# Attention over routed experts: 64-wide TensorE blocks, a new order in the cycle, and score maxima in two instructions

**Profiler page.** How to read it: one execution, slowest core, us unless ns; L and a number is a source line. 1 busy time by engine, 2 the same in 40 slices (tenths; PEclk the granted TensorE clock), 3 DMA queues, 4 the chain that set the end, 5 groups by cost and what they waited for, 6 DMA issues and landing times.

```text
span 1086.7 us, 25715 instructions
## 1 busy us (share of the span) xinstructions
PE 1056.1 (97%) x8148; PEld 820.1 (75%) x8148; DVE 813.4 (75%) x1956; ACT 859.7 (79%) x2949; POOL 672.6 (62%) x767
## 2 busy tenths in 40 slices
PE   3799999999999999999999999999999999999998
PEld 2577877878777787777878777777777878787786
DVE  6788687777877778687777877778687777867652
ACT  2388788797887878788797887878788797887875
POOL 2176667565756657667565766657667575766655
PEclk8699999999999999999999999999999999999999
DMA  5000000000000000000000000000000000000000
GB/s 192 0 2 2 7 2 0 5 0 5 0 0 5 0 5 0 5 0 0 5 0 5 0 0 5 0 5 0 5 0 0 5 1 6 1 2 6 2 6 6
DMA packets 9493, 7.78 MB, mean 7 GB/s; under 512 B 1896, under 2 KB 8176, under 8 KB 9456
## 3 DMA queue, kind: packets, MB, share of 16 engines
q1 hardware_dynamic: 9024, 7.04, 1.9%
q10 hardware_dynamic: 432, 0.26, 0.1%
HBM read 5.20 MB, written 2.10 MB: 7 GB/s over the span
## 4 chain that ended last, share of the span: by engine, by line
PE 96%; DVE 1%; ACT 1%; issue 1%; DMA 0%; POOL 0%; DVEq 0%; POOLq 0%; ACTq 0%
PE ps_s L878 23%; PE ps_v L902 22%; PE ps_t L890 22%; PE ps_m L861 6%; PE ps_m L919 5%; PE ps_v L867 5%; PE ps_m L862 5%; PE ps_v L808 1%; PE ps_m L808 1%; PE ps_v L837 1%; ACT prob L365 1%; PE ps_m L911 1%; PE ps_m L818 1%; PE ps_m L819 1%; PE ps_m L822 1%
## 5 line engine op out<-in xcount | busy, mean ns | idle before, releaser
L230 POOL TENSOR_TENSOR prob<-prob,fac 128x512 f32<-128x512 f32 x512 | 516.7, 1041 | 301.3 <-DVE fac L660 301.2
L365 ACT ACTIVATE prob<-ps_s,negmax 128x256 f32<-128x256 f32 x1024 | 473.0, 494 | 69.6 <-DVE negmax L648 69.5
L648 DVE TENSOR_REDUCE negmax<-ps_s 128x4 f32<-128x1024 f32 x256 | 304.1, 1218 | 43.4 <-PE ps_s L878 43.4
L371 ACT ACTIVATE probT<-ps_t 128x512 f32<-128x512 f32 x512 | 285.5, 628 | 19.3 <-PE ps_t L890 14.2
L890 PE MATMUL ps_t<-ident,prob 128*128 128x128 f32 x2048 | 275.8, 276 | 0.3 <-ACT probT L371 0.3
L878 PE MATMUL ps_s<-k_m,q_m 64*128 64x256 f32 x2048 | 259.2, 392 | 4.4 <-ACT prob L365 3.3
L890 PEld LDWEIGHTS ps_t<-ident,prob 128*128 128x128 f32 x2048 | 227.0, 141 | 30.5 <-issue 1.6
L902 PE MATMUL ps_v<-probT,v_m 128*64 128x256 f32 x2048 | 249.3, 385 | 0.2 <-DVE o_m L666 0.2
L878 PEld LDWEIGHTS ps_s<-k_m,q_m 64*128 64x128 f32 x2048 | 188.8, 188 | 71.7 <-ACT prob L365 35.1
L365 ACT ACTIVATION_READ_ACCUMULATOR prob<-ps_s,negmax 128x1 f32 x1024 | 231.9, 226 | 0.0
L902 PEld LDWEIGHTS ps_v<-probT,v_m 128*64 128x64 f32 x2048 | 135.6, 136 | 78.6 <-issue 20.4
(11 more groups left out here) (128 smaller groups left out, 854.0 us busy)
## 6 DMA issues: line engine op xcount, KB each, us to landing
out<-xs SPq DMA_DIRECT2D x16, 128.0 KB, 1.8
xs<-in_x SPq DMA_DIRECT2D x1, 640.0 KB, 10.0
q_w<-in_qW SPq DMA_DIRECT2D x1, 512.0 KB, 5.9
k_w<-in_kW SPq DMA_DIRECT2D x1, 512.0 KB, 6.8
v_w<-in_vW SPq DMA_DIRECT2D x1, 512.0 KB, 7.6
v_b<-in_vb SPq DMA_DIRECT2D x1, 512.0 KB, 8.4
o_w<-in_oW SPq DMA_DIRECT2D x1, 512.0 KB, 8.9
w_gates<-in_W ACTq DMA_DIRECT2D x1, 256.0 KB, 2.9
```

The costliest lines, as they stand in the source:

```text
L230: pool.tensor_tensor(pr, pr, bc(fac[:, u * 4 + 2 * h:u * 4 + 2 * h + 2], T), ALU.mult).then_inc(s["scaled_ready"], 1)
L365: act.activation(prob[u][:, c * T:(c + 1) * T], ps_s[r][:, c * T:(c + 1) * T], ACT.Exp, bias=negmax[:, u * 4 + c:u * 4 + c + 1], accum_out ...
L371: act.activation(probT[2 * (p % 2) + r][:, h * 512:(h + 1) * 512], ps_t[h][:, :], ACT.Copy).then_inc(s["pT_ready"], 1)
L648: dve.tensor_reduce(negmax[:, u * 4:u * 4 + 4], ps_s[r][:, :].rearrange("p (c k) -> p c k", c=4), AX.X, ALU.max, negate=True).then_inc(s[" ...
```

**Timings so far.**

- median of 3 runs: 1088.93 us
- the profiled execution, time / span: 1088.57 us / 1086.7 us
- PE busy: 1056.1 us (97%), 8148 matmuls
- PEld busy: 820.1 us (75%)
- ACT busy: 859.7 us (79%)
- DVE busy: 813.4 us (75%)
- POOL busy: 672.6 us (62%)
- chain that ended last: PE 96%, DVE 1%, ACT 1%, issue 1%
- granted clock: 0.987 of full speed over the span

**Reference program.**

```python
h = layernorm(x @ rW1.T + rb1) * ln_g + ln_b           # router
probs = softmax(relu(h) @ rW2.T + rb2)
gates = top-2 of probs, normalised to sum 1
for each of the 8 experts:                             # x: (B, 256, 128), 16 heads of 8
    q, k, v = x @ qw.T + qb, x @ kw.T + kb, x @ vw.T + vb
    p = softmax(q k^T / sqrt(8))
    acc += ((p @ v) @ ow.T + ob) * gate[expert]
```

**Change tried.** Every full 128x128 matmul is issued as two matmuls of 64 stationary columns (`product`), and each 128x128 transpose as two transposes of 64 rows, the two row halves going to two PSUM banks. TensorE's order becomes one stretch with row blocks (transposes of rank 0, scores, transposes of rank 1) and one with column blocks (v, small products, q and k, p @ v). The transposes now belong to pair n-3 and p @ v to pair n-4. ScalarE moves a rank's transposes out of PSUM in one instruction of 1024 columns; k's way out of PSUM goes to VectorE; the order v, q, k replaces q, v there. The maxima of a rank are taken in two instructions of 512 columns. Small products use `ps_m` in place of `ps_v` and move to other cycles.

```diff
-            def to_sbuf(n, p, r, h):
-                act.wait_ge(s["pT_ps"], 4 * n + 2 * r + h + 1)
-                act.activation(probT[2 * (p % 2) + r][:, h * 512:(h + 1) * 512], ps_t[h][:, :], ACT.Copy).then_inc(s["pT_ready"], 1)
+            def to_sbuf(n, p, r):
+                act.wait_ge(s["pT_ps"], 2 * n + r + 1)
+                dst = probT[2 * (p % 2) + r][:, :].rearrange("p (i o q) -> p o i q", o=2, q=64)
+                act.activation(dst, ps_tt[:, :].rearrange("p (o i q) -> p o i q", o=2, q=64),
+                               ACT.Copy).then_inc(s["pT_ready"], 1)
...
@@ ScalarE, cycle @@
+                if exists(n - 3):
+                    to_sbuf(n - 3, (p - 3) % PAIRS, 0)
...
+                exp(n, p, 0, 0)
...
+                for c in range(1, 4):
+                    exp(n, p, 0, c)
+                if exists(n - 3):
+                    to_sbuf(n - 3, (p - 3) % PAIRS, 1)
                 for c in range(4):
                     exp(n, p, 1, c)
...
@@ VectorE @@
+            def k_evac(n, p):
+                dve.tensor_scalar(k_m[p % 2][:, :], ps_m[:, T:2 * T], SCALE, k_b[:, p:p + 1], ALU.mult,
+                                  ALU.add).then_inc(s["k_ready"], 1)
...
-                dve.tensor_reduce(negmax[:, u * 4:u * 4 + 4], ps_s[r][:, :].rearrange("p (c k) -> p c k", c=4), AX.X,
-                                  ALU.max, negate=True).then_inc(s["negmax_ready"], 1)
+                for h in range(2):
+                    dve.tensor_reduce(negmax[:, u * 4 + 2 * h:u * 4 + 2 * h + 2],
+                                      ps_s[r][:, h * 512:(h + 1) * 512].rearrange("p (c k) -> p c k", c=2), AX.X,
+                                      ALU.max, negate=True).then_inc(s["negmax_ready"], 1)
...
@@ VectorE, cycle @@
-                if exists(n - 4):
-                    masked(n - 4, b if p >= 4 else b - 1)
+                if exists(n - 5):
+                    masked(n - 5, b if p >= 5 else b - 1)
...
                 maxes(n, p, 0)
                 maxes(n, p, 1)
...
                 if exists(n + 1):
+                    v_evac(n + 1, (p + 1) % PAIRS)
                     q_evac(n + 1, (p + 1) % PAIRS, b if p + 1 < PAIRS else b + 1)
+                    k_evac(n + 1, (p + 1) % PAIRS)
...
@@ TensorE @@
+            HALVES = (0, 64)
+            def product(dst, left, right, start=True, stop=True):
+                for o in HALVES:
+                    last = pe.matmul(dst[o:o + 64, :], left[:, o:o + 64], right, start=start, stop=stop,
+                                     skip_group_check=not (start and stop))
+                return last
...
             def qk_proj(p, bank=ps_m):
-                pe.matmul(bank[:, 0:T], q_w[:, p * 128:(p + 1) * 128], x_cur[:, :], start=True, stop=True)
-                pe.matmul(bank[:, T:2 * T], k_w[:, p * 128:(p + 1) * 128], x_cur[:, :], start=True,
-                          stop=True).then_inc(s["qk_ps"], 1)
+                product(bank[:, 0:T], q_w[:, p * 128:(p + 1) * 128], x_cur[:, :])
+                product(bank[:, T:2 * T], k_w[:, p * 128:(p + 1) * 128], x_cur[:, :]).then_inc(s["qk_ps"], 1)
...
             def scores(n, p):
...
                     for j in range(2):
+                        if r == 1 and j == 1 and exists(n - 3):
+                            keys_wait(n - 3, 1)
...
+            def keys_wait(n, r):
+                pe.wait_ge(s["scaled_ready"], 4 * n + 2 * r + 2)
+                if r == 1 or exists(n - 1):
+                    pe.wait_ge(s["pT_ready"], 2 * n + r)
             def to_keys(n, p, r):
-                for h in range(2):
-                    pe.wait_ge(s["scaled_ready"], 4 * n + 2 * r + h + 1)
-                    if r == 1 or exists(n - 1):
-                        pe.wait_ge(s["pT_ready"], 4 * n + 2 * r + h - 1)
-                    for j in range(2):
-                        for c in range(2):
-                            last = pe.transpose(ps_t[h][:, c * T + j * 128:c * T + (j + 1) * 128],
-                                                prob[2 * (p % 4) + r][:, h * 512 + j * T + c * 128:h * 512 + j * T + (c + 1) * 128],
-                                                ident[:, :])
-                    last.then_inc(s["pT_ps"], 1)
+                for i in range(8):
+                    h, c, j = i // 4, i // 2 % 2, i % 2
+                    for o in HALVES:
+                        last = pe.transpose(ps_t[o // 64][:, i * 64:(i + 1) * 64],
+                                            prob[2 * (p % 4) + r][o:o + 64, h * 512 + j * T + c * 128:h * 512 + j * T + (c + 1) * 128],
+                                            ident[o:o + 64, o:o + 64])
+                last.then_inc(s["pT_ps"], 1)
             def values(n, p, v_done):
                 pe.wait_ge(s["v_ready"], v_done)
                 for r in range(2):
-                    pe.wait_ge(s["pT_ready"], 4 * n + 2 * r + 2)
+                    pe.wait_ge(s["pT_ready"], 2 * n + r + 1)
                     for c in range(2):
+                        if r == 1 and c == 1 and exists(n + 4):
+                            keys_wait(n + 2, 0)
...
@@ TensorE, cycle: the new order @@
+                if exists(n - 3):
...
+                    to_keys(n - 3, (p - 3) % PAIRS, 0)
                 scores(n, p)
+                if exists(n - 3):
+                    to_keys(n - 3, (p - 3) % PAIRS, 1)
+                if exists(n + 1):
+                    ps_m_free(b, p, q2, q1)
...
+                if exists(n + 1):
...
+                    ps_v_emptied(n)
+                    v_proj((p + 1) % PAIRS)
+                    small_m_free(p, q2, q1)
+                    qk_proj((p + 1) % PAIRS)
...
+                    values(n - 4, (p - 4) % PAIRS, n + 2 if exists(n + 1) else n + 1)
```

More of the change, by code:

```diff
@@ L138, in xlstm_moe_attention @@
         ps_s = [ps(f"ps_s{i}", [128, 1024]) for i in range(2)]
-        ps_t = [ps(f"ps_t{i}", [128, 512]) for i in range(2)]
+        ps_tt = ps("ps_t", [128, 1024])
+        ps_t = [ps_tt[:, i * 512:(i + 1) * 512] for i in range(2)]
         ps_v = ps("ps_v", [128, 512])
         ps_m = ps("ps_m", [128, 512])
+        small_m = ps_m[:, 0:T]
         names = """x_in x_first x_next w_in w_first w_small kb_ready zero ident_ready consts b_ready tail_zero expand_ready
@@ L291, in _ @@
                 cycle(B - 1, p, None, None, None)
+            summed(LAST - 4, PAIRS - 5, B - 1)
+            scaled(LAST, PAIRS - 1, 0)
             summed(LAST - 3, PAIRS - 4, B - 1)
-            scaled(LAST, PAIRS - 1, 0)
             scaled(LAST, PAIRS - 1, 1)
@@ L385, in cycle @@
                 if q2 is not None and p == 5:
[L386 to L399, removed]
+                    choices_t(q2)
+                for c in range(1, 4):
+                    exp(n, p, 0, c)
+                if exists(n - 3):
+                    to_sbuf(n - 3, (p - 3) % PAIRS, 1)
                 for c in range(4):
                     exp(n, p, 1, c)
+                if q1 is not None and p == 0:
+                    forget_input(q1)
                 if q1 is not None and p == 1:
-                    forget_input(q1)
-                if q1 is not None and p == 2:
                     output_z(q1)
-                if q2 is not None and p == 6:
-                    choices_t(q2)
+                if q2 is not None and p == 4:
+                    gate_exp(q2)
                 if q1 is not None and p == 7:
                     hidden_tokens(q1)
[L410 to L414, removed]
+            normed_t(0, ps_v)
             forget_input(0)
@@ L429, in _ @@
             act.mul(k_b[:, :], k_b[:, :], SCALE).then_inc(s["kb_ready"], 1)
-            routed_t(0)
-            router_hidden_t(0)
+            routed_t(0, ps_v)
+            router_hidden_t(0, ps_v)
             gate_exp(0)
@@ L449, in _ @@
                 cycle(B - 1, p, None, None, None)
-            for n in (LAST - 1, LAST):
+            for n in (LAST - 2, LAST - 1, LAST):
                 for r in range(2):
-                    for h in range(2):
-                        to_sbuf(n, n % PAIRS, r, h)
+                    to_sbuf(n, n % PAIRS, r)
         @block.vector
@@ L673, in cycle @@
                 n = PAIRS * b + p
-                if exists(n - 4):
-                    masked(n - 4, b if p >= 4 else b - 1)
+                if exists(n - 5):
+                    masked(n - 5, b if p >= 5 else b - 1)
+                if q2 is not None and p == 3:
+                    router_hidden(q2)
+                if p == 5 and exists(n - PAIRS):
+                    finished(b - 1)
+                if q2 is not None and p == 6:
+                    masks(q2)
+                maxes(n, p, 0)
+                maxes(n, p, 1)
                 if q2 is not None and p == 0:
                     mean_square(q2)
[L678 to L683, removed]
                 if exists(n + 1):
+                    v_evac(n + 1, (p + 1) % PAIRS)
                     q_evac(n + 1, (p + 1) % PAIRS, b if p + 1 < PAIRS else b + 1)
```

(180 more changed lines are left out.)

87 lines of the change are left out of this document (34 added, 53 removed).

**Predicted.** TensorE (PE) was taken to bound the kernel, busy 1056.1 of 1086.7 us; transposes and one shape change fewer save about 0.45 us a cycle, times 128 cycles 58 us, giving 1031 us, range 970 to 1100.

**After the run.** Faster: a run takes 2.9% less time than it did.

The changed kernel takes 1054.32 us, median of 4 runs (1051.02 to 1065.72), against 1088.36 us for the kernel before in the same runs. The ratio is 0.9708 (95% interval 0.9634 to 0.9782): 34 us faster. The profiled execution took 1053.08 us with a span of 1051.3 us.

The account below looks back on a forecast made before the run.

Parts of the forecast that it names:

- The transposes: TensorE's half-size transposes: 0.73 us for a rank, 0.14 us less than before, twice a cycle.
- the mild way to end slower: At p @ v: a wait of 0.6 us a cycle for v behind the maxima, about 1108 us; slower in all 0.27.
- The products gain nothing in rate: TensorE's products: no gain in rate from halves; a full 256-column matmul is spaced 0.22 us, two halves cost 0.24 us.
- The shape change: TensorE's cycle changes block shape twice and not three times, which saves about 0.17 us.
- The maxima in two instructions: VectorE: about 0.06 us for each of the two extra maxima, part of its growth from 6.35 to about 6.9 us.
- The strong way to end slower: Half transposes spaced like whole ones, 1.74 us a rank: PE gains 1.57 us a cycle, about 1290 us; slower in all 0.27.

**Why the prediction was right, and what it sized wrongly.**

The prediction was 1031 us in a range of 970 to 1100, faster. The direction and the mechanism held: TensorE had no idle time in its steady part, its own list became shorter, and the time followed, to 1054.32 us, though only by 34 us of the 67 us that TensorE's busy time fell. The main cause is the half-size transposes. With whole transposes alone put back the kernel took 1135.73 us, 81 us more; that holds two further changes of block shape too, but by the starts a sequence's transposes take 9.3 us where they took 14.9, which is 90 us over the 16 sequences. Two terms of the sum were off in opposite directions, so that the forecast came within 23 us is in part luck.

**The transposes were mis-sized.** The prediction took 0.73 us a rank, 0.14 us less than before, between two bounds: streaming at half cost (0.44 us) and weight loads one after the other (0.87 us). Measured were 0.55 and 0.62 us, against 0.87 and 1.04 us: 0.74 us a cycle saved and not 0.28 us. The weight loads of the two row halves do overlap: 4096 loads, recorded at a mean of 139 ns each, keep the weight path busy for 164.3 us, 40 ns a load, where the 2048 whole ones before (141 ns each) took 227.0 us, 111 ns a load. The Trainium skill, in "TensorEngine Tiling (Array Packing)", section Key Properties, says that tiles can load weights and multiply in parallel; the trace agrees, by those 40 ns.

**Waits and the small transposes were left out of the sum.** The prediction let PE's saving pass into the time whole. It named v's evacuation behind both ranks' maxima, but only as the mild way to end slower, with 0.6 us a cycle. The wait came at a third of that: over a sequence, p @ v starts 1.5 us later than 0.43 us behind k each time, 0.19 us a cycle. With the maxima over half the keys it is gone and the kernel takes 1033.53 us, 21 us less. The prediction did not see the waits for small results that `ps_m` now has to give back before q's product: they add up to 1.3 us a sequence between v's and q's products. Of these, the profile puts down 6.0 us to the router's hidden layer (`hr_T`) and 4.8 us to the gates (`g_T`) over the run, against 0.5 us and none in the kernel before. Nor did it count that the small transposes become matmuls against the identity in column halves: 2.3 us a sequence where they took 1.4. These three are some 24, 21 and 14 us over the 16 sequences, as estimates from one sequence; only the first was tested by a run of its own.

**The products gain nothing in rate: right.** A 256-column product takes 0.43 us in halves and 0.44 us whole.

**The shape change: right in size, wrong in place.** The prediction counted 0.17 us a cycle, 22 us in all, for one change of block shape fewer (between blocks of 64 rows, whole matmuls and blocks of 64 columns). With whole products put back the kernel took 1077.48 us, 23 us more. But a cycle without small products did not move (6.44 against 6.43 us), since the wait for v hides it; the loss lies in the cycles with small products, above all where one stood whole between column blocks and row blocks. The Trainium skill, in the same page and section, says that a change of tiling mode drains TensorE; the trace agrees in direction: the router's first product took 0.60 us there as four whole matmuls and 0.36 us as eight halves, and in the kernel before q's product took 0.54 us right behind row blocks and 0.44 us behind whole matmuls.

**The maxima in two instructions** were counted only as a cost on VectorE, about 0.06 us each, which is about right (13 us over the run, 0.05 us for each of the 256 added). They are a gain: with one instruction a rank the kernel took 1069.34 us, 15 us more, because the first exponential starts 0.53 us later and the work behind it moves with it: TensorE's scores and p @ v, which have to wait for what comes out of it, take 0.9 us each more a sequence.

**The strong way to end slower** (half transposes spaced like whole ones, about 1290 us) did not come: 0.55 us and not 1.74 us a rank.

**What to carry to other kernels.**

Half of a 128x128 identity is two 64x64 blocks of zeros, and a whole transpose multiplies by them too; sixteen 64-row transposes into two banks took 0.55 us here where eight whole ones took 0.87 us for the same data, the halves beside other row blocks and the whole ones beside other whole matmuls. A helper that splits every matmul can catch transposes as well: the small ones here went from 0.27 to 0.49 us. When the engine that sets the time gets a shorter list, write down for each of its next waits which instruction of another engine stands in front: here VectorE's maxima in front of v's evacuation kept up to 21 us of the gain (with maxima over half the keys the kernel took 1033.53 us and not 1054.32). An instruction that is split costs its engine a little, but its first half can release another engine early: 13 us of VectorE's time bought about 15 us of the kernel's.

**What the runs showed of the hardware that was not expected.**

VectorE's small products of the gates (128x16, both operands in SBUF) took a mean of 175 ns before and 921 ns after, where they run behind the instruction that makes `fac` and so beside GpSimd's scaling of the probabilities. The changed kernel's timeline:

```profile
577.50 4.03 POOL L232 TENSOR_TENSOR prob<-prob,fac 128x512 f32<-128x512 f32 x4 [1.34 <-DVE fac L656]
...
578.59 1.97 DVE L610 TENSOR_TENSOR g_e<-goh,gate 128x16 f32<-128x16 f32 x2
```

In these rows each took about as long as one of GpSimd's instructions (1.97 / 2 = 0.99 us and 4.03 / 4 = 1.01 us). The Trainium skill, in "SBUF — State Buffer", section SBUF: two separate sides, says that a VectorE instruction with two SBUF inputs and a GpSimd instruction that reads SBUF take one port pair in turn, each for the whole instruction; the trace agrees, by these durations. With the gates at their old place, ahead of `fac`, VectorE would be some 24 us less busy in this one group, as an estimate (29.5 - 5.6); whether that moves the end was not tried.
